# Attention stage of a graph layer: four side tiles a turn in the first half and three in the second

### What does this kernel compute?

```python
x = x + gnn(xn, edges, self_w, self_b, neigh_w, neigh_b) + mix(xn)     # xn = layernorm(x), 6250 x 512
x = x + moe(layernorm(x))

def gnn(x, row, col, ...):
    agg = segment_sum(x[col], row)
    return relu(x @ self_w.T + self_b + agg @ neigh_w.T + neigh_b)

def flow_attention(x, ...):                     # the core of mix: 8 heads of 64
    q, k = sigmoid(x @ Wq + bq), sigmoid(x @ Wk + bk)
    v = x @ Wv + bv
    sink_incoming    = 1 / einsum(q + EPS, k.sum(rows) + EPS)
    source_outgoing  = 1 / einsum(k + EPS, q.sum(rows) + EPS)
    conserved_sink   = einsum(q + EPS, (k * source_outgoing).sum(rows) + EPS)
    conserved_source = clip(einsum(k + EPS, (q * sink_incoming).sum(rows) + EPS), -1, 1)
    kv = einsum(k, v * softmax(conserved_source) * S)
    o = einsum(q * sink_incoming, kv) * sigmoid(conserved_sink)
    return o @ Wo + bo
```

### Which lines change?

SIDE1 becomes 4 and SIDE2 becomes 3, so 28 of the 49 side tiles are done in the first half and 21 in the second, in place of 21 and 28. The parity of the double buffers follows, and in the second half nothing stands any more behind the fourth VectorE operation of a turn.

```diff
-        SIDE1, SIDE2 = 3, 4
+        SIDE1, SIDE2 = 4, 3
         assert (SIDE1 + SIDE2) * turns7 == TILES
...
         def side_tile(t, s, i, second):
-            return (SIDE1 * turns7 + SIDE2 * t + i, (1 + i) % 2) if second else (SIDE1 * t + i, (s + i) % 2)
+            return (SIDE1 * turns7 + SIDE2 * t + i, (s + i) % 2) if second else (SIDE1 * t + i, i % 2)
...
                 def mix_turn(t, s):
                     def between(i):
-                        if not (isinstance(t, int) and t == 0):
+                        if i < SIDE2 and not (isinstance(t, int) and t == 0):
                             tile_self(t - 1, 1 - s, i, True)
```

### What does the profiler show before the change?

The page is one execution under the profiler, slowest core; times in us unless marked ns, Lnnn a source line. Parts: engine busy times, 40 slices in busy tenths (PEclk is TensorE's granted clock), DMA queues, the critical chain, the costliest instruction groups (busy, mean ns, idle before and its releaser), DMA issues. The chain is left out here.

```text
span 3132.8 us, 43904 instructions
## 1 busy us (share of the span) xinstructions
PE 2737.0 (87%) x11446; PEld 1866.3 (60%) x11447; DVE 2203.0 (70%) x3541; ACT 739.1 (24%) x1253; POOL 2003.3 (64%) x2393
## 2 busy tenths in 40 slices
PE   4959999979977887979999999999998797898898
PEld 1427888854646775734444444444443695687787
DVE  9944555546646664858888888888887889566566
ACT  1003333311101113711111111111111453333333
POOL 0057777757777764657777777777776431566665
PEclk8879999999998898989999999999999556999999
DMA  3314444454655665667777777777778773676564
GB/s 108 114 31 152 153 153 152 154 182 157 230 192 187 229 203 182 206 190 240 242 237 246 235 242 238 240 238 239 242 235 198 253 256 103 223 268 214 185 204 152
DMA packets 284505, 618.95 MB, mean 198 GB/s; under 512 B 58226, under 2 KB 63355, under 8 KB 284434
## 3 DMA queue, kind: packets, MB, share of 16 engines
q0 software_dynamic: 120416, 316.67, 33.5%
q1 hardware_dynamic: 134448, 249.22, 23.4%
q10 hardware_dynamic: 29570, 52.20, 4.8%
HBM read 462.17 MB, written 161.39 MB: 199 GB/s over the span
## 5 line engine op out<-in xcount | busy, mean ns | idle before, releaser
L1628 POOL DMA_INDIRECT gathered<-y_d,table x834 | 811.0, 972 | 260.0 <-issue 189.9
L212 POOL DMA_INDIRECT rec_d<-rec,to x782 | 781.0, 999 | 229.8 <-issue 227.7
L1639 PE MATMUL PA<-gathered,onehot 128*128 128x512 f32 x1668 | 757.8, 596 | 27.0 <-DMA gathered<-y_d,table 25.0
L1731 DVE TENSOR_TENSOR agg<-agg,PA 128x512 f32 x834 | 570.8, 684 | 209.5 <-PE PA L1639 136.6
L1639 PEld LDWEIGHTS PA<-gathered,onehot 128*128 128x128 f32 x1668 | 305.7, 191 | 342.0 <-issue 265.4
L2469 DVE TENSOR_TENSOR ZLm<-PTZm,ZHm 128x512 fp32r<-128x512 f32 x112 | 77.5, 692 | 146.4 <-ACT ZHm L2443 146.4
L206 POOL COPY to<-place_i 128x17 int32 (+3 forms) x59 | 13.3, 226 | 228.2 <-DVE place_i L607 171.7
L2358 POOL DMA_INDIRECT ZX<-zx_d,from_m x112 | 121.6, 1085 | 29.8 <-issue 22.0
L2398 PE MATMUL PHm<-e_hi,ZHm 128*128 x448 | 136.2, 304 | 3.1 <-DVE ZLm L2469 2.5
L1716 DVE TENSOR_TENSOR onehot<-PC,row_f 128x768 f32<-128x768 f32 x139 | 132.0, 950 | 0.0
L2398 PE MATMUL PHm<-e_hi,ZLm 128*128 x448 | 126.3, 282 | 0.0
(11 more groups left out here) (454 smaller groups left out, 6684.4 us busy)
## 6 DMA issues: line engine op xcount, KB each, us to landing
Qc<-q_d SPq DMA_DIRECT2D x14, 1792.0 KB, 14.2
Kc<-k_d SPq DMA_DIRECT2D x14, 1792.0 KB, 11.0
gathered<-y_d,table POOLq DMA_INDIRECT x834, 3.8
xn_d<-XN SPq DMA_DIRECT2D x49, 256.0 KB, 3.2
q_d<-Q SPq DMA_DIRECT2D x49, 256.0 KB, 2.0
k_d<-K SPq DMA_DIRECT2D x49, 256.0 KB
v_d<-V SPq DMA_DIRECT2D x49, 256.0 KB, 2.0
XNc<-xn_d ACTq DMA_DIRECT2D x49, 256.0 KB
```

Of the source, the lines that this page charges most:

```text
L212: e.indirect_dma_start(dest, bass.IndirectOffsetOnAxis(to[s][0:rows, j:j + 1], 0), rec[s][0:rows, 2 * j:2 * j + 2], None).then_inc(scat.se ...
L1628: e.indirect_dma_start(gathered[t % 2][j][:, :], None, y_d, bass.IndirectOffsetOnAxis(table[:, GRP * t + j, 0:1], 0))\
L1639: e.matmul(PA[j][:, :], onehot[s][:, j, :], gathered[s][j][:, :], start=True, stop=True)\
L1731: e.tensor_tensor(rows, rows, PA[j][:, :], ALU.add).then_inc(f_add.sem, 1)
```

### What were the times without the change?

| | us |
|---|---|
| median of 3 runs (lowest to highest) | 3133.36 (3133.0 to 3136.73) |
| the profiled execution, its own time | 3134.59 |
| span of the profile | 3132.8 |
| seven turns of the first half, first dot product to the last side tile | 689.8 to 913.8 |
| seven turns of the second half, first dot product to the last side tile | 926.8 to 1200.2 |
| GpSimd's last scatter of the stage | starts at 1156.91 |
| second half, load of q (1792 KB), issue to landing: least, median, most | 16.2, 18.0, 18.8 |

### What was predicted before the run?

The prediction took TensorE to bound first-half turns and a ring of waits, with q's load almost as long, the second half. +41.5 - 9 - 5.9 = +26.6 us gave 3159 us, between 3149 and 3171.

### Did it help?

Change in run time: +0.76%.

The changed kernel takes 3156.7 us (median of 4 runs, 3155.39 to 3157.97) where the kernel before, run again beside it, takes 3133.18 us: a ratio of 1.0076, 95% interval 1.0063 to 1.0088, so 23.5 us slower. The profiled execution took 3156.06 us, its span is 3153.9 us.

A forecast was written before the change was run, and what follows sets the result against it.

The forecast's parts named there:

- its sum of +26.6: Whole kernel: +41.5 us in the first half, -9 in six second-half turns, -5.9 after the last kv.
- Nothing in the first half can hide a tile: First half: TensorE is busy for the whole 30.10 us turn, so each of seven turns grows by 5.93 us, +41.5 us.
- VectorE is busy for only 20.2 us of the turn: First half: the reason given beside TensorE's full turn why seven turns each grow by 5.93 us.
- The second-half turn is a ring through VectorE: Second half: XL, low-clock side tile, next tile's SO, reduction, exponentials, v, next product and XL in a ring; TensorE just waits longer.
- the 9 us forecast: Second half: TensorE's wait for XL, 4.91 us a turn before, was to grow to near 9 us.
- the strongest way to the other side: Second half gives back a whole tile, 5.93 us, in each of seven turns: 3132 us; chance of faster 0.02.
- 1.5 us a turn for six turns, -9 us: Second half: each of six turns gets 1.5 us shorter, with the clamp following the reduction and q's load almost as long a ring.
- allowed 2.2 for it: Second half: the clamp can follow the reduction, ending at 1091.8, and not the SO addition, ending at 1094.0: 2.2 us.
- just in time: Second half: q's load lands a median of 18.0 us after issue, needed within about 18.2; fewer side transfers shorten it a little.
- -5.9 us in the tail: After the last kv of the second half one side tile is left in place of two: -5.9 us.

### Why was the prediction right, with two steps mis-sized?

The prediction was 3159 us (3149 to 3171; its sum of +26.6 gives 3160); the kernel took 3156.7 us against 3133.2 before. The main cause of the slowdown: seven side tiles were moved from turns (of the second half) with a ring of waits that leaves TensorE idle into turns (of the first half) in which TensorE is never idle. They cost 42.5 us there and gave back 19.5 us where they came from, +23.7 us at the end of the stage with 0.7 us in between. (XL is the operand of a side tile that VectorE writes last, SO the output that VectorE forms from its matmuls, kv the products of k and v on TensorE.)

- "Nothing in the first half can hide a tile, 5.93 us in each of seven turns, +41.5 us": right. The first half ended 42.5 us later and its turns went from 30.1 to 36.2 us with TensorE busy throughout at the full clock. Seven matmuls of zeros a turn added to the kernel before, with no other engine or transfer touched, gave the same 36.2 us turn and a ratio of 1.0137 to that kernel (1.012 to 1.0154), +43 us. With 22 matmuls taken from the first side tile of each first-half turn of the changed kernel, the kernel took 3130.75 us, 26 us less, at a turn of 31.9 us.
- The reason given, that VectorE is busy for only 20.2 us of the turn, was too loose, and it was luck that the sum did not suffer. With the same 22 matmuls taken from the fourth tile instead, nothing was gained: a ratio of 1.0091 to the kernel before, where the changed kernel has 1.0076. TensorE then waited 3.9 us for an XL that stands behind a 3.88 us reduction and ran the next tile partly at the low clock, 7.7 to 8.3 us in place of 6.0. VectorE, idle for 40% of such a turn, still set the time, by the order of its operations; in the changed kernel that XL is ready 0.6 us ahead of its use.
- "The second-half turn is a ring through VectorE, in which the fourth tile mostly stood beside": right. With the fourth tile's 22 matmuls taken out of the second half of the kernel before, 7 times 5.0 us of TensorE's work, the kernel was only 8.8 us faster (ratio 0.9972), and TensorE still waited for XL twice in each of five turns, 3.9 and 2.4 to 4.7 us. In the changed kernel the wait for XL grew from between 4.9 and 6.5 us to between 8.6 and 9.9, near the 9 us forecast. This also answers the strongest way to the other side, that the second half gives back a whole tile in each of seven turns: it gave back 19.5 us of 41.5.
- "1.5 us a turn for six turns, -9 us": mis-sized. It was 2.5 us a turn, 15.1 us in six. The clamp, VectorE's last step ahead of the exponentials, stood directly behind the reduction instead of behind an SO, which gave 2.1 us a turn, 12.6 in six. The prediction allowed 2.2 for it and held 0.7 back for the load of q, which it read as just in time, landing after 18.0 us and needed within 18.2. In fact VectorE was ready for it 17.4 to 17.7 us after its issue and already waited for q in three of the six turns before, 2.4 us in all; in the changed kernel q landed a median of 15.2 us after its issue and held up one turn, by 1.1 us. So the load did not take 0.7 us a turn from the gain but added 0.2. That it is the tile's transfers that shortened the landing is supported by the kernel before without the fourth tile's matmuls but with its transfers: there it stayed at 17.5 us, and VectorE waited for q in five turns. The last 0.2 us a turn lie in the tile at the low clock, which takes anything from 7.4 to 8.8 us and in these six turns took 1.2 us less in all than before. The Trainium skill ("DMA: Bandwidth & Descriptors", "Issuing engines are not separate DMA queues") says that transfers run on the same 16 DMA engines and interleave, whichever engine issued them; the traces agree, since the side tiles' transfers go out on ScalarE's queue and the load of q on SyncE's, and q lands after 16.9 to 18.0 us beside four tiles a turn and after 15.1 to 15.7 beside three.
- "-5.9 us in the tail": also mis-sized, it was 4.4. One tile less did run after the last kv, but the tile before that kv now followed a wait of 5.0 us, not 1.0, and took 7.5 us at a partly low clock in place of 6.0. This step forgot the clock that the prediction had named for the other turns.
- The low clock is part of the second half's ring: with TensorE kept busy by zeros through the wait, the granted clock was 1.00, the tile 6.0 us, and the kernel 9.7 us faster than the changed one (ratio 1.0045 against 1.0076). The Trainium skill ("TensorE: Matmul & The Clock Gate", "What's actually happening") has the default state of the clock as throttled, with activity releasing it; the trace agrees, with a granted clock of 0.84 in a turn with the wait and of 1.00 with the wait filled. The Trainium skill (the same page, "Wait — 56ns, not 53.3ns?") gives 426.7 and 215.7 ns from the start of one 512-column matmul to the next at 1.2 and 2.4 GHz. The trace agrees on the first, with 427 ns, and has 228 ns for the second in this stream, which loads new weights for each.

The misses of the second half, 6.1 us more given back in the turns and 1.5 less in the tail, and the 1.0 and 0.7 us more in and behind the first half, add up to a stage 2.9 us shorter than forecast. That the forecast came within 3 us is therefore partly luck, as the misses cancel in part. The 0.7 us lie in the stretch that ends when the first q lands: with q loaded ahead of k it fell from 14.3 to 8.8 us, and the kernel took 3143.25 us, a ratio of 1.0043.

### What carries over to other kernels?

When side work can be put into one of two stages, compare the rings, not the busy shares: a tile cost 6.1 us in the turn that TensorE fills and 2.8 us in the one whose ring mostly runs past it. There it must stand where its helpers on other engines are not queued behind long operations. Before counting on a gain from removing work, look for the next ring: here the XL behind the reduction was ready only 0.6 us before TensorE needed it, and the load of q was already late in three of six turns. A wait that empties TensorE can be paid twice, once as idle time and once in the tile that follows it at the low clock: here it was so after waits of 3.9 us and more, and not after those of 1.0 to 1.7 us, behind which a tile took 6.0 us.

### What did the runs show of the hardware?

- Leaving out 22 matmuls made a turn longer: 36.2 to 37.4 us, since the 3.9 us wait that they uncovered cost another 1.6 to 2.3 us in the next tile, the first of whose matmuls started 427 ns apart in place of 228 ns.
- After waits of 8.6 to 9.9 us (changed kernel) the tile at the low clock took 7.5 to 8.8 us, after waits of 4.9 to 6.5 us (kernel before) 7.6 to 8.8: a longer wait made it no slower.
- Nine matmuls of zeros in each of seven turns, 7.7 us of work a turn with no result, made the kernel 9.7 us faster than without them (ratios of 1.0045 and 1.0076).
- A load of 1792 KB, issued behind one of the same size, landed a median of 16.9 to 18.0 us after its issue in three kernels with four side tiles' transfers a turn beside it, and of 15.1 to 15.7 us in four kernels with three; put first, it landed after 10.7 us.
